# Marks and bucket numbers kept in a PSUM bank, edge rows in a ring of three banks by half groups

**Profiler page.** One profiled execution on the slowest core, in us unless ns is written; L12 is line 12 of the kernel. 1 busy time (PEld: TensorE's weight loads), 2 busy tenths in 40 slices (PEclk: granted clock), 3 DMA queues, 4 the chain that ended last, 5 costly groups with the idle time before them and its releaser, 6 DMA issues.

```text
span 531.9 us, 9578 instructions
## 1 busy us (share of the span) xinstructions
PE 437.5 (82%) x3133; PEld 395.2 (74%) x3133; DVE 328.3 (62%) x1306; ACT 280.7 (53%) x524; POOL 364.1 (68%) x406
## 2 busy tenths in 40 slices
PE   6626779899999999898589799838979769887794
PEld 4425669878797878878489788738969759887673
DVE  7888254535656658555525657526957656878893
ACT  3344845775867786786646675353364542000073
POOL 4777777677677777777777777777777777774000
PEclk9877666987999998988888899887998898989998
DMA  8998994654849587888444969996999895678621
GB/s 172 303 353 247 288 260 125 204 152 116 292 131 294 153 261 229 253 252 264 152 136 141 327 203 351 333 352 215 339 363 308 252 322 202 213 216 231 170 65 43
DMA packets 62323, 123.48 MB, mean 232 GB/s; under 512 B 9369, under 2 KB 33374, under 8 KB 62270
## 3 DMA queue, kind: packets, MB, share of 16 engines
q1 hardware_dynamic: 49598, 91.25, 57.3%
q0 software_dynamic: 12672, 31.58, 17.9%
HBM read 71.53 MB, written 51.25 MB: 231 GB/s over the span
## 4 chain that ended last, share of the span: by engine, by line
PE 49%; DVE 15%; POOL 12%; DMA 10%; issue 8%; ACT 5%; SPq 0%; ACTq 0%; DVEq 0%; POOLq 0%
PE bank L1252 15%; POOL slots_dram L565 12%; PE bank L1261 11%; PE bank L1232 10%; DVE oh L771 5%; DMA slots_dram<-pay,pos_i 4%; DMA dstb<-in_dst 4%; PE bank L1204 3%; PE bank L1282 2%; PE bank L1285 2%; DMA rows<-slots_dram 1%; PE bank L1182 1%; ACT pay L1058 1%; DVE pos L648 1%; ACT eo L1046 1%
## 5 line engine op out<-in xcount | busy, mean ns | idle before, releaser
L565 POOL DMA_INDIRECT slots_dram<-pay,pos_i x300 | 294.4, 981 | 98.7 <-issue 89.6
L1252 PE MATMUL bank<-rows,oh 128*125 128x130 f32 x1100 | 148.2, 297 | 41.2 <-DVE oh L771 40.9
L1252 PEld LDWEIGHTS bank<-rows,oh 128*125 128x125 f32 x1100 | 141.3, 207 | 46.4 <-issue 44.2
L1046 ACT ACTIVATE eo<-dstb,minus_lane 64x256 f32<-64x256 int32 x190 | 85.1, 494 | 73.8 <-DMA dstb<-in_dst 60.6
L1232 PE MATMUL bank<-pw,eo 128*128 128x128 f32 x856 | 118.8, 298 | 0.7 <-issue 0.7
L1232 PEld LDWEIGHTS bank<-pw,eo 128*128 128x128 f32 x856 | 112.8, 212 | 8.2 <-issue 7.9
L771 DVE TENSOR_SCALAR oh<-marks,rows 128x125 f32<-128x125 f32 x550 | 113.6, 292 | 8.0 <-DMA rows<-slots_dram 6.7
L548 POOL DMA_INDIRECT pairs_dram<-pay,pos_c x64 | 64.2, 1004 | 23.4 <-issue 17.7
L1261 PE MATMUL bank<-hid,xch 116*128 116x131 f32 (+1 forms) x512 | 67.5, 290 | 12.5 <-DVE xch L721 8.5
L1261 PEld LDWEIGHTS bank<-hid,xch 116*128 116x128 f32 (+1 forms) x512 | 64.4, 203 | 14.9 <-issue 9.8
L1051 ACT ACTIVATE eo<-eo,one 64x512 f32<-64x512 f32 x95 | 68.3, 719 | 3.1
(11 more groups left out here) (196 smaller groups left out, 358.6 us busy)
## 6 DMA issues: line engine op xcount, KB each, us to landing
rows<-slots_dram SPq DMA_DIRECT2D x24, 864.0 KB
dstb<-in_dst SPq DMA_DIRECT2D x54, 256.0 KB
eo<-in_edges_T SPq DMA_DIRECT2D x54, 256.0 KB, 5.0
rows<-pairs_dram SPq DMA_DIRECT2D x12, 864.0 KB
slots_dram<-zeros SPq DMA_DIRECT2D x9, 756.0 KB, 6.9
slots_dram<-pay,pos_i POOLq DMA_INDIRECT x300
rows<-slots_dram SPq DMA_DIRECT2D x8, 432.0 KB
rows<-slots_dram SPq DMA_DIRECT2D x16, 216.0 KB
```

Source lines behind the costliest of these rows:

```text
L565: pool.indirect_dma_start(out=slots_dram[:, :], out_offset=bass.IndirectOffsetOnAxis(ap=pos_i[:, u, k:k + 1], axis=0), in_=pay[:, u, k, :] ...
L1046: last = A.activation(eo[p, g % EB, a * HB:(a + 1) * HB], dstb[p, g % DB // 2, a * HB:(a + 1) * HB], ACT.Square, bias=minus_lane[p, g // 2 ...
L1252: last = T.matmul(o[0:BN, v * SW:(v + 1) * SW], oh2[:, r % 2, n, :], rows[:, sum_no[r] % RR, n, 0:SW], start=(t == 0), stop=(t == TB[ph] - ...
```

**Old kernel.**

| what | before |
|---|---|
| median of the timed runs | 529.32 us |
| the profiled execution: its own time / its span | 533.64 us / 531.9 us |
| TensorE matmuls busy | 437.5 us (82%) |
| VectorE busy | 328.3 us (62%) |
| ScalarE busy | 280.7 us (53%) |
| GpSimd busy | 364.1 us (68%) |
| mean granted TensorE clock | 0.895 |

**Reference program.**

```python
h = jnp.maximum(_layernorm(x), 0.0)                     # 3125 x 64
msg = jnp.concatenate([h[dst], edge_attr], axis=1)      # 53125 x 128
m = jax.nn.relu(msg @ W1a.T + b1a)                      # 53125 x 128
m = m @ W1b.T + b1b
sums = jax.ops.segment_sum(m, src, num_segments=3125)
counts = jax.ops.segment_sum(ones, src, num_segments=3125)
agg = sums / jnp.maximum(counts, 1.0)[:, None]
z = jax.nn.relu(jnp.concatenate([h, agg], axis=1) @ W2a.T + b2a) @ W2b.T + b2b
out = x + jnp.concatenate([z, h], axis=1) @ Wr.T + br
```

**Patch.** The results of `hidden` go through banks 0, 1 and 2 by half groups (four tiles, one bank each), in place of banks 0 to 3 by whole groups. So the relu of a group is two instructions of half the size, and the second half of a group's matmuls waits until the first half of the group before is taken out. Bank 3 then holds a copy of the marks 1 to 125 and of the 26 bucket numbers, each copied once by VectorE. The comparisons of `ranks_a` and of `hots` read that copy in place of the one in SBUF. In the tail the results of `z1` alternate between banks 2 and 6, and the second of them waits for a check that reads bank 6.

```diff
--- before.py
+++ after.py
@@ -293,6 +293,9 @@
         bank = ctx.enter_context(nc.psum_tensor("bank", [128, 8, 512], f32))
         RANK_ALL = bank[:, 6, 0:(PK + 1) * NQ].rearrange("p (k b) -> p k b", b=NQ)
         RANK = RANK_ALL[:, 0:PK, :]
+
+        marks_near, buckets_near = bank[:, 3, 0:BN], bank[:, 3, BN:BN + NQ]
+        HIDDEN_BANKS, Z_BANKS = 3, (2, 6)
 
         names = dict(
             hp="hT_margins_zeroed", sz="sums_zeroed", eqc="chunk_buckets_compared", rb="chunk_rows_counted", cw="chunk_rows_moved_on", hm="hidden_marks_set", ohp="unit_onehots_made", ak="unit_copied", posc="chunk_rows_ready", late="chunk_constants_made", zero="zeros_made", pad="row_ends_set", id="identity_made", const="constants_made", v="vector_step",
@@ -634,7 +637,7 @@
                 eq, twos, fours = eq_all[:, j % 2], twos_all[:, j % 2], fours_all[:, j % 2]
                 if j >= 2:
                     dve.wait_ge(S["rk"], j - 1)
-                link(V.tensor_tensor(eq, q.unsqueeze(2).to_broadcast((128, PK, NQ)), bucket_row[:].unsqueeze(1).to_broadcast((128, PK, NQ)), ALU.is_equal))
+                link(V.tensor_tensor(eq, q.unsqueeze(2).to_broadcast((128, PK, NQ)), buckets_near.unsqueeze(1).to_broadcast((128, PK, NQ)), ALU.is_equal))
                 eq_two = eq.rearrange("p (m s) b -> p m s b", s=2)
                 link(V.tensor_tensor(twos, eq_two[:, :, 0, :], eq_two[:, :, 1, :], ALU.add))
                 twos_two = twos.rearrange("p (m s) b -> p m s b", s=2)
@@ -768,7 +771,7 @@
                     dve.wait_ge(S["ag"], r - 1)
                 dve.wait_ge(s_rows[sum_no[r] % RR], loads_of_ring(r))
                 for t in range(m * TB[ph]):
-                    last = V.tensor_scalar(oh2[:, r % 2, t, :], marks[:], rows[:, sum_no[r] % RR, t, MARK:ONE], None, ALU.is_equal)
+                    last = V.tensor_scalar(oh2[:, r % 2, t, :], marks_near, rows[:, sum_no[r] % RR, t, MARK:ONE], None, ALU.is_equal)
                 last.then_inc(S["oh2"], 1)
 
             def summed(r):
@@ -857,6 +860,7 @@
                 V.tensor_reduce(col_stat[:, 1, :], cols_in[:], axis=AX.X, op=ALU.min).then_inc(S["bc"], 1)
 
             dve.wait_ge(S["const"], 2)
+            link(V.tensor_copy(buckets_near, bucket_row[:]))
             ranks_a(0)
             onehot(0)
             for i in range(NP):
@@ -877,6 +881,8 @@
                     variance(2)
                     make_h(2)
                     V.memset(sums[:], 0.0).then_inc(S["sz"], 1)
+                    dve.wait_ge(S["const"], 4)
+                    link(V.tensor_copy(marks_near, marks[:]))
                     late_lanes()
                     chunk_marks()
                 if i == 2:
@@ -918,7 +924,7 @@
                 dve.wait_ge(S["z"], q + 1)
                 if q >= 2:
                     dve.wait_ge(S["zr"], q - 1)
-                V.tensor_tensor(zt[:, q % 2, 0:n], bank[:, 2 + q % 2, 0:n], zh[:, b0 * BN:b0 * BN + n], ALU.add).then_inc(S["za"], 1)
+                V.tensor_tensor(zt[:, q % 2, 0:n], bank[:, Z_BANKS[q % 2], 0:n], zh[:, b0 * BN:b0 * BN + n], ALU.add).then_inc(S["za"], 1)
 
             def add_out(q):
                 r, b0, m = tails[q]
@@ -1019,8 +1025,7 @@
                 A.copy(pw[p, g % WB, :, :], bank[p, 7, :].rearrange("p (k h) -> p k h", h=HID)).then_inc(S["pc"], 1)
 
             def relu(g):
-                act.wait_ge(S["H"], g + 1)
-                b = 2 * (g % 2)
+                act.wait_ge(S["H_half" if KT[g] > K // 2 else "H"], g + 1)
                 if g in C_GROUPS:
                     c = C_GROUPS.index(g)
                     if c >= HR:
@@ -1032,7 +1037,15 @@
                     if n >= PB:
                         act.wait_ge(s_sc[u], scatters_of(u, n))
                     target = pay[:, u, 0:KT[g], 0:HID]
-                A.activation(target, bank[:, b:b + 2, :].rearrange("p b (k h) -> p (b k) h", h=HID)[:, 0:KT[g], :], ACT.Relu).then_inc(S["rl"], 1)
+                n = min(K // 2, KT[g])
+                halves = [bank[:, (2 * g + half) % HIDDEN_BANKS, :].rearrange("p (k h) -> p k h", h=HID) for half in (0, 1)]
+                first = A.activation(target[:, 0:n, :], halves[0][:, 0:n, :], ACT.Relu)
+                if KT[g] <= n:
+                    first.then_inc(S["rl"], 1)
+                    return
+                first.then_inc(S["rl_half"], 1)
+                act.wait_ge(S["H"], g + 1)
+                A.activation(target[:, n:KT[g], :], halves[1][:, 0:KT[g] - n, :], ACT.Relu).then_inc(S["rl"], 1)
 
             def onehot(g):
                 act.wait_ge(s_dst[g % DB], 16 * (g // DB + 1))
@@ -1058,12 +1071,6 @@
                 A.copy(pay2[:, c % CR, u, :].rearrange("p (h w) -> p h w", w=RW)[:, :, 0:HW],
                        bank[:, 4 + r % 2, 0:2 * HW].rearrange("p (h w) -> p h w", w=HW)).then_inc(S["ak"], 1)
 
-            def relu_first_group():
-                act.wait_ge(S["H_half"], 1)
-                A.activation(pay[:, 0, 0:K // 2, 0:HID], bank[:, 0, :].rearrange("p (k h) -> p k h", h=HID), ACT.Relu).then_inc(S["rl_half"], 1)
-                act.wait_ge(S["H"], 1)
-                A.activation(pay[:, 0, K // 2:K, 0:HID], bank[:, 1, :].rearrange("p (k h) -> p k h", h=HID), ACT.Relu).then_inc(S["rl"], 1)
-
             def late_weights():
                 act.wait_ge(S["wm"], 1)
                 A.copy(wc[:], bank[:, 4, 0:HID])
@@ -1078,7 +1085,7 @@
             evacuate_hT(0)
             copy_window(0)
             copy_window(1)
-            relu_first_group()
+            relu(0)
             relu(1)
             squares(1)
             deviation(1)
@@ -1224,14 +1231,16 @@
                     pe.wait_ge(S["rl"], g - 1)
                 for k in range(KT[g]):
                     a = k // (K // KW)
+                    if k == K // 2 and g >= 1:
+                        pe.wait_ge(S["rl_half"], g)
                     if k % (K // KW) == 0:
                         if g < ACT_FROM:
                             pe.wait_ge(S["oh"], KW * g + a + 1)
                         else:
                             pe.wait_ge(S["oha"], 2 * (g - ACT_FROM) + a // 2 + 1)
-                    last = T.matmul(bank[:, 2 * (g % 2) + k // 4, (k % 4) * HID:(k % 4 + 1) * HID], eo[:, u, k * 128:(k + 1) * 128],
+                    last = T.matmul(bank[:, (2 * g + k // 4) % HIDDEN_BANKS, (k % 4) * HID:(k % 4 + 1) * HID], eo[:, u, k * 128:(k + 1) * 128],
                                     pw[:, g % WB, a, :], start=True, stop=True, skip_group_check=True)
-                    if g == 0 and k == K // 2 - 1:
+                    if KT[g] > K // 2 and k == K // 2 - 1:
                         last.then_inc(S["H_half"], 1)
                 last.then_inc(S["H"], 1)
 
@@ -1338,9 +1347,11 @@
                 pe.wait_ge(S["sTe"], q + 1)
                 if q == 0:
                     pe.wait_ge(S["rl"], NG)
+                if q == 1:
+                    pe.wait_ge(S["bd"], 1)
                 if q >= 2:
                     pe.wait_ge(S["za"], q - 1)
-                T.matmul(bank[:, 2 + q % 2, 0:m * BN], wc[:], sbarT[:, q % 2, 0:m * BN], start=True, stop=True).then_inc(S["z"], 1)
+                T.matmul(bank[:, Z_BANKS[q % 2], 0:m * BN], wc[:], sbarT[:, q % 2, 0:m * BN], start=True, stop=True).then_inc(S["z"], 1)
 
             def outs(q):
                 r, b0, m = tails[q]
```

**Effect.** Run time went up by 0.83%.

The changed kernel took 536.68 us (median of 20 runs, 531.55 to 539.72) where the kernel before took 531.94 us beside it (20 runs, 527.97 to 537.05). The ratio is 1.0083, with a 95% interval of 1.0056 to 1.0111: slower by 4.7 us in the medians. The ratios use only executions within 1.5% of the fastest of their kernel, so they can differ a little from the ratio of two medians.

The account below looks back on a forecast made before the run. GpSimd's 364 indirect DMAs, one per 1.25 us, were taken to pace about 455 us, with about 75 us outside. The sum was 529.3 + 0.3 for copies - 1.3 for closer comparisons, 528.3 us, range 520 to 538 us.

Parts of the forecast that it names:

- within 1%: For the whole kernel: a time within 1% of the kernel before, chance 0.46.
- these rows show no difference for PSUM: At the 550 comparisons: profile rows of 585 ns with or without a bank, and 677 ns, show no PSUM effect.
- two readings: Bank operations in the profile: 416 elements at 585 ns, the same as SBUF only, and a 500-element scalar operation at 677 ns.
- A gain or a loss of up to 50 ns each remains possible: At the 550 comparisons: each could change by up to 50 ns, up to 27 us of VectorE time in all.
- 0.66 us / 3 = 0.22 us: In the tail: three comparisons in 0.66 us, taken as one per 0.22 us.
- a gain of 1.3 us: In the sum for the whole kernel: 1.3 us off as the weighted effect of slightly closer comparisons.
- About 455 us of the span are set by a rate that the change leaves alone: Where the change acts: GpSimd issues 364 indirect DMAs, one per 1.25 us, about 455 us, unchanged.
- the cost mostly behind that scatter: After GpSimd's last scatter: 50 tail comparisons are 2.5 us either way, the rounds before the tail about as much.
- The strongest way to the other side: Comparisons 50 ns longer, TensorE held 0.6 us at 26 waits, plus the tail: near 541 us; slower by over 1%, chance 0.24.
- TensorE waits for the first relu half of the group before, which should mostly be done: Between groups: TensorE's added wait for the previous group's first relu half, expected mostly done, with no time in the sum.
- the second fixed part of each relu: On ScalarE: splitting each relu adds a fixed part, but ScalarE is 53% busy; no time in the sum.

Follow-up runs that it names:

- the ring alone: The changed kernel with marks and bucket numbers read from SBUF and bank 3 empty, timed against the kernel before: 532.35 us beside 530.88 us, ratio 1.0032.

**Why the prediction was wrong.**

The prediction was 528.3 us, 1 us under the 529.3 us then known, in a range of 520 to 538 us and with "within 1%" as the likeliest. The measured 536.68 us and the ratio of 1.0083 lie in both, but the kernel became slower where a small gain was forecast.

**The main cause.** The change makes each of 550 comparisons of 125 float32 elements longer, because out of PSUM VectorE takes one element per cycle (1.04 ns) and out of SBUF two (0.52 ns each). A comparison takes 338 ns and not 278 ns (medians), 0.256 us from one to the next and not 0.197 us, 32 us more of busy VectorE. With the comparisons out of SBUF and all else as changed, the ratio to the kernel before was 1.0032 and not 1.0083; with comparisons out of SBUF that were laid out to run at one element per cycle (334 ns), it was 1.0104.

**The step that failed: "these rows show no difference for PSUM".** The prediction put the longer comparison at nothing on the strength of two readings. The first was a 500-element operation out of a bank at 677 ns. At 1.04 ns an element, 677 ns leaves 157 ns beside the elements and the comparison's 278 ns leaves 148 ns, so the two look alike. But 677 ns was the mean of a group of two shapes ("+1 forms"): six of 500 elements at 733 ns and one of 125 elements at 343 ns. That last one was the comparison to be priced, and it was 65 ns over the SBUF form. The second reading compared two operations with two tensors each, one with a bank and one without, both 585 ns. Operations with two float32 tensors went at about the same rate in either place: out of SBUF 624 ns for 448 elements and 1224 ns for 1024 (1.04 ns an element), with a bank 419 ns for 260 and 557 ns for 390 (1.06 ns). They have nothing to lose by PSUM and say nothing of an operation with one tensor, which has.

**"A gain or a loss of up to 50 ns each remains possible".** The loss was 60 ns each in the medians, and 59 ns in the distance from one to the next. The prediction took this distance as 0.66 us / 3 = 0.22 us, which counts the whole last comparison in; it was 0.197 us. The sum nevertheless took a gain of 1.3 us, by chances and not by a row, and no run shows such a gain from closer comparisons.

**"About 455 us of the span are set by a rate that the change leaves alone".** GpSimd does issue 40 DMAs in 50 us before and after. But TensorE and VectorE walk beside it with almost no slack, and the comparisons lie on their path between the edge groups: TensorE waited 0.50 us for a round of two sums in one stretch before, and 1.38 and 0.81 us in the same stretch after. In sum these waits were 40.9 to 46.0 us in the four kernels with comparisons of 274 to 279 ns, and 48.4 to 54.6 us in the three with longer ones. GpSimd's last scatter came 3.8 us earlier after the change, and the first means behind it 2.6 us later. The prediction looked for the cost mostly behind that scatter, in the 50 comparisons of the tail and the rounds just before it. With the last 100 comparisons out of SBUF again, the ratio was 1.0111 and the way from scatter to first means 24.4 us: nothing measurable came back, as the work had fallen behind before. The strongest way to the other side, as the prediction put it, was this one (50 ns each, TensorE held at its waits). Its direction was right and its price too high: 541 us is 12 us over the kernel before, and its own terms, 26 waits of 0.6 us and 2.5 us in the tail, add up to 18 us and 547 us, where 4.7 us were measured.

**The rate was not left alone either.** GpSimd's indirect DMAs and the comparisons out of SBUF at two elements per cycle lengthen one another. Between 60 and 500 us, 60 of the DMAs took 1.00 us or more before, and 49 of these overlapped a comparison, against 56 of the 269 shorter ones. After the change 120 overlapped a comparison, and none of the 4 long ones was among them. Comparisons reached 496 ns before and at most 350 ns after. The mean DMA fell from 981 to 963 ns and from 1004 to 961 ns. This is a gain that the prediction did not see, and it is one likely reason why 32 us of VectorE cost only 4.7 us. How much of it reaches the end is not settled. With comparisons of half the width out of PSUM, as busy as those out of SBUF (110.7 us and 113.9 us), the ratio was 0.986, against 1.0032 with full width out of SBUF; but that kernel also leaves out half of the columns, and a part of this gap stands without a cause.

**"TensorE waits for the first relu half of the group before, which should mostly be done".** Mostly, yes: one wait stands out in the trace, 1.7 us at 51 us. With the ring of three banks and all comparisons out of SBUF the ratio was 1.0032, with the same half relus and four banks 0.9985. So the ring is likely some 1.7 us of the loss, a term that the sum left at nothing. That the second fixed part of each relu costs nothing fits these runs.

**What to carry to other kernels.**

Before an operand is moved to PSUM, ask whether its instruction has one tensor in SBUF at two elements per cycle: two sizes of it in the trace give the slope, 0.52 or 1.04 ns an element. Read group means with the shapes kept apart; the row that prices the change may be hidden in "+1 forms". An engine that issues at a steady pace does not hide another that has no slack beside it: look at where each of them stands when the steady one ends (here 17.5 us and 24.0 us from the last scatter to the first means). Then shorten the suspected work, here by half the columns, to learn which share of its time reaches the end.

**What the runs showed of the hardware that was not expected.**

- A float32 operation with one tensor lost the two elements per cycle in SBUF when its source was read as 25 pieces of 5 with gaps, into one whole piece: 334 ns for 125 elements, where contiguous marks took 279 ns.
- A PSUM source adds next to nothing fixed for this operation: 338 - 125 x 1.04 = 208 ns, against 334 - 130 = 204 ns out of SBUF at the same rate. The Trainium skill, "VectorE: DVE Perf Modes", in the section on the TRN2 errata, has 120 cycles for PSUM and 58 for SBUF beside the elements. Those 62 cycles (an estimate of 64 ns at 1.04 ns each) are not between the two in these runs, and the measurement decides: from one comparison to the next it is 256 ns out of PSUM, where the skill's figure gives an estimate of 255 ns, and 250 ns out of SBUF at the same rate, where it gives an estimate of 190 ns.
- Collisions with GpSimd hurt both sides. The Trainium skill, "SBUF — State Buffer", "Who interferes with whom", says that VectorE's two-port operations and GpSimd shut each other out of a shared pair of ports. The runs agree: with the marks in SBUF at one element per cycle, no comparison went over 346 ns, against 512 ns with the ring alone, where they run at two. Not every such overlap makes a DMA long: before the change 51 overlapped a 256-element comparison of slot numbers, at two elements per cycle out of SBUF, and 2 of these took 1.00 us or more, though these comparisons reached 555 ns.
- A bucket comparison whose two tensors both lie in SBUF also coincides with long DMAs: 10 of the 60 long ones before, none after, when one of the tensors came from PSUM. Beyond 0.96 us each, the 15 DMAs that overlapped a bucket comparison before took 3.6 us in sum, and the 102 that overlapped only one of the many mark comparisons took 3.6 us as well. So about half of what GpSimd gained in this stretch goes with the 26 bucket numbers in the bank.
